# First layer of the small network for two batches at once, late weights split in other steps

**Profile.** One profiled execution on the slowest core, in us unless ns is written; L12 is line 12 of the kernel. 1 busy time (PEld: TensorE's weight loads), 2 busy tenths in 40 slices (PEclk: granted clock), 3 DMA queues, 4 the chain that ended last, 5 costly groups with the idle time before them and its releaser, 6 DMA issues. The chain is left out here.

```text
span 476.0 us, 10807 instructions; the slowest of 8 cores (463.9 to 476.0 us)
## 1 busy us (share of the span) xinstructions
PE 437.2 (92%) x4237; PEld 376.4 (79%) x4237; DVE 316.9 (67%) x667; ACT 211.8 (45%) x463; POOL 123.8 (26%) x206
## 2 busy tenths in 40 slices
PE   7879999999959999999999999998987989987896
PEld 7768788888838888988888788886876868865685
DVE  4698578787734787787877888768422235996322
ACT  5325363664612754637547366471632132304440
POOL 5424133231302432324423223120100012510000
PEclk9979999999985999999999999999998997999999
DMA  6359675684996264564676645647520050000000
GB/s 183 82 120 231 150 208 133 164 220 86 206 252 150 96 158 105 134 188 129 171 234 143 192 102 141 166 122 200 166 79 11 1 198 2 0 2 0 1 1 17
DMA packets 47778, 58.83 MB, mean 124 GB/s; under 512 B 8864, under 2 KB 42352, under 8 KB 47728
## 3 DMA queue, kind: packets, MB, share of 16 engines
q1 hardware_dynamic: 46896, 57.51, 46.5%
q10 hardware_dynamic: 832, 0.63, 0.5%
HBM read 30.28 MB, written 0.20 MB: 64 GB/s over the span
## 5 line engine op out<-in xcount | busy, mean ns | idle before, releaser
L698 DVE TENSOR_REDUCE mx<-psum 100x4 f32<-100x1444 f32 (+1 forms) x72 | 106.6, 1489 | 21.5 <-PE psum L905 21.5
L544 ACT ACTIVATE prob<-psum 120x800 f32<-120x800 f32 (+1 forms) x96 | 75.4, 843 | 26.7 <-PE psum L926 26.7
L926 PE MATMUL psum<-qstack,kstack 128*122 128x200 f32 x384 | 56.6, 284 | 2.7 <-ACT prob L544 1.6
L971 PE MATMUL psum<-e 128*128 128x256 f32 x224 | 54.3, 386 | 0.0
L926 PEld LDWEIGHTS psum<-qstack,kstack 128*122 128x122 f32 x384 | 48.5, 186 | 7.1 <-ACT prob L544 5.4
L857 PE MATMUL psum<-wctx,cparts 128*122 128x256 f32 (+1 forms) x255 | 46.2, 313 | 1.4 <-POOL cparts L237 1.2
L971 PEld LDWEIGHTS psum<-e 128*128 128x128 f32 x224 | 40.5, 190 | 6.6 <-issue 2.1
L857 PE MATMUL psum<-cparts,wctx 128*128 128x362 f32 x180 | 40.7, 361 | 1.7 <-DVE klo L672 1.7
L857 PEld LDWEIGHTS psum<-wctx,cparts 128*122 128x122 f32 x255 | 36.6, 193 | 3.2 <-POOL cparts L237 1.4
L242 DVE SCALAR_TENSOR_TENSOR cparts<-cparts,negupper,ctx 128x362 fp32r<-128x362 f32 x16 | 19.9, 1247 | 25.5 <-ACT cparts L232 25.4
L944 PE MATMUL psum<-prob,v 120*32 120x100 f32 (+1 forms) x1536 | 36.5, 250 | 0.0
(11 more groups left out here) (230 smaller groups left out, 755.1 us busy)
## 6 DMA issues: line engine op xcount, KB each, us to landing
kstack<-khi SPq DMA_DIRECT2D x128, 90.5 KB, 3.3
e<-in_w1T SPq DMA_DIRECT2D x16, 512.0 KB, 4.4
e<-in_w SPq DMA_DIRECT2D x16, 512.0 KB, 6.0
qstack<-qhi SPq DMA_DIRECT2D x128, 50.0 KB, 2.0
kstack<-klo SPq DMA_DIRECT2D x64, 90.5 KB, 2.7
ctx<-in_ctxT SPq DMA_DIRECT2D x15, 361.0 KB, 4.4
qstack<-qlo SPq DMA_DIRECT2D x64, 50.0 KB, 2.1
xs<-in_x SPq DMA_DIRECT2D x1, 800.0 KB
```

Source lines behind the costliest of these rows:

```text
L544: nc.scalar.activation(prob[0:MSIZE[mc], mc, 8 * h:8 * h + 8, :].rearrange("p (g j) s -> p g (j s)", g=2), psum[0:MSIZE[mc], 2 * h:2 * h + ...
L698: nc.vector.reduce_max(mx[:, 8 * c + 2 * q + a:8 * c + 2 * (q + heads):2], psum[0:S, q:q + heads, 0:M], AX.X).then_inc(quad_free, 1)
L926: last = nc.tensor.matmul(bank(2 * h + q // 2, 4 * S, parts=MWIDE)[:, 2 * S * (q % 2):2 * S * (q % 2) + 2 * S], kstack[:, b % 2, h, q, chu ...
L971: last = nc.tensor.matmul(bank(bk, D), e1[:, e % 2, k, 128 * mo:128 * mo + 128], e2[:, e % 2, k, :], start=k == 0, stop=k == 3)
```

**Old kernel.**

- median of 3 executions: 478.9 us (474.58 to 481.22)
- the profiled execution: its time, its span on the slowest core: 477.73 us, 476.0 us
- spans of the 8 cores: 463.9 to 476.0 us
- mean granted TensorE clock of the 8 cores: 0.968 to 0.982
- busy on the slowest core: PE, DVE, ACT, POOL: 437.2 (92%), 316.9 (67%), 211.8 (45%), 123.8 us (26%)
- first layer, L1077: matmul instructions, busy: 256, 34.0 us
- second layer, L1091: matmul instructions, busy: 128, 31.3 us
- first layer's activations, L617: instructions, median of one: 64, 346 ns

**Reference program.**

```python
def _L0_xattn_ref(x, y, Wq, bq, Wk, bk, Wv, bv, W1, b1, W2, b2):     # 16 heads of 16
    ...
    out = jnp.einsum('bhnm,bmhd->bnhd', attn, v).reshape(B, N, 256)
    h = jax.nn.relu(out @ W1 + b1)          # 256 -> 512: the small network's first layer
    return h @ W2 + b2                      # 512 -> 256: its second layer
...
x = x + tanh(g_xattn[0]) * _L0_xattn_ref(_layernorm(x), ctx, ...)
x = x + tanh(g_ffn[0])   * _L0_ffn_ref(_layernorm(x), ...)    # normalises q over all 16 batches
x = x + tanh(g_xattn[1]) * _L1_xattn_ref(_layernorm(x), ctx, ...)   # 8 heads of 64; late weights Wk1, Wv1
x = x + tanh(g_ffn[1])   * _L1_ffn_ref(_layernorm(x), w1, w2)       # linear experts, summed over all
```

**Patch.** The first layer of batches t - 1 and t is computed in one go in the even steps (t odd, up to t = 13): the turned outputs of both stand side by side in oT, so each matmul has 200 moving columns, and the 512 outputs go half to bank 7 and half to bank 6. Odd steps have no first layer. Batches 14 and 15 go alone as before. The second layer, the norm and the Gram matrix of batch b - 2 are done in step b; step 15 finishes batches 13 and 14, step 16 batch 15. The expert-free steps are 6 and 12 in place of 6 and 11, and the late weights are split in steps 6 and 12 in place of 5 and 8; Wv1 is loaded two steps later. The bias bo1 goes to the buffer of b2.

```diff
-        hT = sb1("hT", [128, 4, S])
+        hT = sb1("hT", [128, 4, 2 * S])
...
+        LAST_PAIRED = B - 3
+        def hidden_of(t):
+            return [t] if t > LAST_PAIRED else [t - 1, t] if t % 2 else []
+        def finished(b):
+            return [b - 2] if 2 <= b < B - 1 else [b - 1] if b >= B - 1 else []
+        def pair_slot(t):
+            return t % 2 if t <= LAST_PAIRED else 0
...
-        HOSTS = [b for b in range(B + 1) if b not in (0, 6, 11)]
+        HOSTS = [b for b in range(B + 1) if b not in (0, 6, 12)]
...
-        LATER_AT = [5, 8]
+        LATER_AT = [6, 12]
...
-                    if b == LATER_AT[0]:
+                    if b == LATER_AT[0] + 1:
                         sp.wait_ge(wparts_ready, 9)
                         load_context_weights(wlate, wstage_loaded[1], Wv1)
... ScalarE
+                        n = S * pair_slot(t)
                         for k in range(2):
-                            last = nc.scalar.activation(oT[:, k, :], bank(7, 2, S)[:, k, :], ACT.Identity, bias=bvs[:, k:k + 1])
+                            last = nc.scalar.activation(oT2[:, k, n:n + S], bank(7, 2, S)[:, k, :], ACT.Identity, bias=bvs[:, k:k + 1])
...
+                    if b == B - 1:
+                        halve_normalised(LAST_PAIRED)
...
+                    if len(hidden_of(t)) == 2:
+                        act.wait_ge(tail_full, tail("hT", t) + 1)
+                        for k in range(2):
+                            last = nc.scalar.activation(hT[:, k, :], bank(7, 2, 2 * S)[:, k, :], ACT.Relu, bias=b1s[:, k:k + 1])
+                        last.then_inc(tail_free, 1)
+                        act.wait_ge(h2_full, (t + 1) // 2)
+                        for k in range(2):
+                            last = nc.scalar.activation(hT[:, 2 + k, :], bank(6, 2, 2 * S)[:, k, :], ACT.Relu, bias=b1s[:, 2 + k:3 + k])
+                        last.then_inc(h2_free, 1)
... VectorE
+                    if b == B - 1:
+                        add_mlp(LAST_PAIRED)
... TensorE
+                    def second_layer(batches):
+                        for u in batches:
+                            open_tail("y", u)
+                            need(pe, h2_free, (min(t, LAST_PAIRED) + 1) // 2)
+                            for k in range(4):
+                                last = nc.tensor.matmul(bank(7, D, parts=S), hT[:, k, S * pair_slot(u):S * pair_slot(u) + S], w2s[:, k, :],
+                                                        start=k == 0, stop=k == 3)
+                            last.then_inc(tail_full, 1)
...
+                    if not hidden_of(t):
+                        second_layer(finished(b))
+                    if len(hidden_of(t)) == 2:
...
+                        open_tail("hT")
+                        for half, done in ((0, tail_full), (1, h2_full)):
+                            for mo in range(2 * half, 2 * half + 2):
+                                for k in range(2):
+                                    last = nc.tensor.matmul(bank(7 - half, 2, 2 * S)[:, mo % 2, :], w1s[:, k, 128 * mo:128 * mo + 128],
+                                                            oT2[:, k, :], start=k == 0, stop=k == 1)
+                            last.then_inc(done, 1)
                     if peak:
                         scores(b + 1, 3)
...
+                    if hidden_of(t):
+                        second_layer(finished(b))
                     if b == B - 1:
                         values(b)
+                        gram_of(LAST_PAIRED)
```

More of the change, by code:

```diff
@@ L67, in program @@
         bvs = sb("bvs", [128, 2])
-        b1s = sb("b1s", [128, 4]); b2b = sb("b2b", [S, D]); bo1b = sb("bo1b", [S, D])
+        b1s = sb("b1s", [128, 4]); b2b = sb("b2b", [S, D]); bo1b = b2b
         gb2 = sb("gb2", [S, D]); gbo = sb("gbo", [S, D])
@@ L129, in program @@
         quad_full = sem("quad_full"); quad_free = sem("quad_free"); m_full = sem("m_full"); m_free = sem("m_free")
-        o_full = sem("o_full"); o_free = sem("o_free")
+        o_full = sem("o_full"); o_free = sem("o_free"); h2_full = sem("h2_full"); h2_free = sem("h2_free")
         tail_full = sem("tail_full"); tail_free = sem("tail_free")
@@ L146, in need @@
                 eng.wait_ge(s, value)
-        TAIL = ["nat", "oT", "hT", "y", "gram"]
         OWN_AT = {B - 3: 0, B - 2: 1}
-        OWN_TAIL = TAIL[:4] + ["x2T", "down", "qf", "gram"]
+        LAST_PAIRED = B - 3
[5 more added lines that the diff above has]
+            return t % 2 if t <= LAST_PAIRED else 0
+        TAIL = []
+        for b in range(1, B + 1):
+            t = b - 1
+            if b == B - 1:
+                TAIL.append(("y", LAST_PAIRED))
+            TAIL += [("nat", t), ("oT", t)]
+            if hidden_of(t):
+                TAIL.append(("hT", t))
+            TAIL += [("y", u) for u in finished(b)]
+            if b == B - 1:
+                TAIL.append(("gram", LAST_PAIRED))
+            if t in OWN_AT:
+                TAIL += [(name, t) for name in ("x2T", "down", "qf")]
+            TAIL += [("gram", u) for u in finished(b)]
         def stages(b):
             return [0 <= b + i < B for i in (0, 1, 2, 3, -1)]
-        HOSTS = [b for b in range(B + 1) if b not in (0, 6, 11)]
+        HOSTS = [b for b in range(B + 1) if b not in (0, 6, 12)]
         LATE = range(len(HOSTS), B)
@@ L193, in tail @@
         def tail(name, t):
-            before = sum(u < t for u in OWN_AT)
-            return t * len(TAIL) + before * (len(OWN_TAIL) - len(TAIL)) + (OWN_TAIL if t in OWN_AT else TAIL).index(name)
+            return TAIL.index((name, t))
+        oT2 = oT[:].rearrange("p a s -> p (a s)").rearrange("p (k n) -> p k n", k=2)
         STEPS = range(1, B + 1)
@@ L351, in _ @@
                     if b == 6:
+                        sp.wait_ge(consts_ready, 3)
                         sp.dma_start(bo1b[:], bo1.partition_broadcast(S)).then_inc(bo1_loaded, 16)
@@ L429, in root2, with sum_normalised @@
                     nc.gpsimd.tensor_tensor(rstd[:, 1, :], vare[:, 1, :], half[0:S, :], ALU.pow).then_inc(ln2_rstd, 1)
+                def sum_normalised(t):
+                    pool.wait_ge(xl2_ready, t + 1)
+                    pool.wait_ge(xsum_done, t + 1)
+                    nc.gpsimd.tensor_tensor(xsum[:], xsum[:], xl[:, 1, :], ALU.add).then_inc(xsum_done, 1)
                 def bias_residual(b):
@@ L470, in _ @@
                         bias_residual(b + 2)
-                    if finish:
-                        root2(b - 1)
+                    if b == B - 1:
+                        root2(LAST_PAIRED)
+                        sum_normalised(LAST_PAIRED)
+                    for u in finished(b):
+                        root2(u)
                     if prepare:
                         root1(b + 3)
[L475 to L478, removed]
+                    for u in finished(b):
+                        sum_normalised(u)
                     if prepare:
@@ L545, in exponentials, with halve_normalised @@
                                              psum[0:MSIZE[mc], 2 * h:2 * h + 2, 0:4 * S], ACT.Exp, scale=D0 ** -0.5).then_inc(st_free[h], 1)
+                def halve_normalised(t):
+                    act.wait_ge(xl2_ready, t + 1)
+                    nc.scalar.activation(xh[:], xl[:, 1, :], ACT.Copy, scale=0.5).then_inc(xh_ready, 1)
+                    if t < NB:
+                        nc.scalar.activation(xown[:, t, :], xl[:, 1, :], ACT.Copy, scale=0.5).then_inc(xown_ready, 1)
                 def drain_own_keys(i, *tiles):
@@ L613, in _ @@
                         exponentials(b, 1)
-                    if finish:
+                    if len(hidden_of(t)) == 1:
                         act.wait_ge(tail_full, tail("hT", t) + 1)
                         for k in range(4):
-                            last = nc.scalar.activation(hT[:, k, :], bank(7, 4, S)[:, k, :], ACT.Relu, bias=b1s[:, k:k + 1])
+                            last = nc.scalar.activation(hT[:, k, 0:S], bank(7, 4, S)[:, k, :], ACT.Relu, bias=b1s[:, k:k + 1])
                         last.then_inc(tail_free, 1)
+                    if len(hidden_of(t)) == 2:
[7 more added lines that the diff above has]
+                        last.then_inc(h2_free, 1)
                     if b == B - 1:
@@ L634, in _ @@
                         round_keys(b + 2, 1)
[L635 to L639, removed]
+                    for u in finished(b):
+                        halve_normalised(u)
                     if attend and b < B - 1:
@@ L724, in _, with add_mlp, remainder, add_gram @@
                 nc.vector.memset(kstack[96:128, 0, :, :, :].bitcast(F32), -1.0).then_inc(minus_ready[0], 1)
+                def add_mlp(t):
+                    if t == 0:
+                        dve.wait_ge(loaded, NLOADED)
+                    dve.wait_ge(tail_full, tail("y", t) + 1)
+                    dve.wait_ge(biased, t + 1)
```

(66 more changed lines are left out.)

**Forecast.** It took TensorE to set the pace in the 16 steps. From 478.9 us, less 8.5 for seven pairs, plus 1.5 for maxima, less 0.5 for expert-free steps, plus 1 for DMA and 1 for step 15: 473.4, predicted 473, between 466 and 480.

**After the run.** The kernel now needs 1.3% more time.

| | before | after |
|---|---|---|
| median of 5 executions | 478.9 us (474.58 to 481.22) | 484.61 us (481.26 to 486.34) |
| ratio, 95% interval | | 1.0128, 1.0084 to 1.0171 |
| profiled execution: time, slowest core's span | 477.73, 476.0 us | 484.61, 482.9 us |
| spans of the 8 cores in it | 463.9 to 476.0 us | 474.8 to 482.9 us |
| first layer's matmul instructions | 256 | 144 |

The change made the kernel slower, by 1.3%. The page after, of its slowest core, core 0: the clock row of the slices.

The account below looks back on a forecast made before the run.

Parts of the forecast that it names:

- TensorE sets the pace, and work taken from it shortens the step nearly one for one: In the 16 steps: TensorE is busy 19.67 of 20.00 us in a common step, VectorE 16.17 us.
- 1.5 us of waits: Odd steps, which lose a first layer: row maxima on VectorE begin to show, 0.2 us each, about 1.5 us in all.
- 0.5 us given back: Expert-free steps 6 and 12: they now carry a first layer, which gives back perhaps 0.5 us.
- 16 instructions of 200 columns take 2.70 us where two first layers took 3.92 us: 1.22 us less for a pair: First layer of paired batches: scaled by columns, 0.169 us per instruction; 8.5 us saved for seven pairs.
- Step 15 costs 1 us more: Step 15: finishes two batches, and ScalarE must halve batch 13's norm between two blocks of exponentials; 1 us lost.
- What the delay takes from one end it gives at the other: Both ends of the pipeline: not stated in the prediction; second layer, norms and Gram products "keep their sizes and only move".
- A wait for DMA in step 5 takes 1 us of the gain: At 131 to 143 us: DMA is 94% busy, a transfer sets that time, and 1 us won before is lost.
- The strongest way to the other side: TensorE waits 1 us a step for 16 steps, losing more clock; 487 us; chance 0.06 of slower by over 2%.

**Why the prediction was wrong.**

It said 473 us, 466 to 480, faster; measured were 484.61 us, a ratio of 1.0128 (1.0084 to 1.0171).

**The main cause.** The second layer and all behind it come a step later, so step 15 finishes two batches, and this end of the pipeline lost the most. On an undisturbed core (463.9 us before, 475.2 after) the stretch from step 15 to the end of the pipeline grew from 43.60 to 51.32 us, 7.7 of the 11.3 us lost; over the eight cores its median rose from 45.2 to 51.7 us. With the later finish alone, without any pairing, that stretch took 51.18 us, the kernel 484.11 us, a ratio of 1.0114 (1.0038 to 1.0189), and the fastest core 468.6 us (median) where 463.2 stood: 5.4 of the 12 us that the whole change cost it. The other 6.6 us, by difference, came with the pairing, which was meant to pay for this. It took 0.4 us more for each pair of steps in place of 1.2 us less, 3.7 us in steps 2 to 14 together, and step 1 took 21.5 us where the later finish alone took 19.0. The late weights had no part that shows: moved alone they gave a ratio of 0.9983 (0.9953 to 1.0014).

Point by point:

- *TensorE sets the pace, and work taken from it shortens the step nearly one for one.* This is the step that failed. A step that lost a first layer of 1.96 us got 0.55 us shorter (20.34 to 19.79). The seven pairs were to save 8.5 us, less 1.5 us of waits and plus 0.5 us given back; steps 2 to 14 took 3.7 us more. The four row maxima of a step, 1.66 us each, alternate on VectorE with the four blocks of scores on TensorE, because both use the same PSUM banks, and the transposed scores are written to those banks as well. TensorE at 98% busy hid that this chain was nearly as long as its own work beside it: from the third block of scores to the transposed scores 5.13 us went by before the change (97.99 to 103.12), and still 4.71 us (98.53 to 103.24) without the first layer. Without a first layer in it TensorE waited 1.03 us more for the last maximum; the prediction took 0.2 us. With the maxima over half of the columns that wait shrank to 0.28 us, with 0.38 us more for VectorE behind it, yet a pair of steps was only 0.03 us shorter than without pairing (39.95 against 39.98 us).
- *16 instructions of 200 columns take 2.70 us where two first layers took 3.92 us: 1.22 us less for a pair.* The mechanism was right, the size was off. The wide first layer takes 80.52 - 77.62 = 2.90 us, 1.02 us less. And part of the price of a first layer was that of its place between two blocks of 32-row scores, which stays when it is gone. In the odd steps the second layer stands there now and takes 1.90 us (98.88 to 100.78) in place of 1.55 (101.57 to 103.12, before). The sum of a pair, from the traces: -1.96 for the first layer that the odd step lost, +0.94 for the wider one in the even step (2.90 - 1.96), +0.35 for the second layer and +1.03 for the wait give +0.36 us, measured +0.36 to +0.38.
- *Step 15 costs 1 us more.* It cost 7.7 us with what follows, on an undisturbed core. Of this 4.5 us are work and waits: the second layer of batch 13 and its wait take 2.55 us (338.12 to 340.67), its Gram products and their wait 1.62 us (354.64 to 356.26), and the wait for the block of exponentials was 1.70 us in place of 1.40. The prediction put 1 us on all of this. The other 3.2 us are clock, for which it put nothing. TensorE was busy 2.25 of 4 us, and then the clock was 0.66 for 5 us: 0.89 us more for the first layer of batch 14 and 0.76 us more for the expert's product. Another drop, to 0.57 from 363 to 367 us, cost 1.2 us in ten instructions (2.97 in place of 1.74 us) and 0.3 us in the four ahead of them. How much clock goes differs from core to core: this core lost none in the stretch before the change, while five others were 3.4 to 6.8 us at the lower level; after it all eight were, 3.4 to 13.7 us. The Trainium skill, Perfetto Trace Analysis, Matmul Optimizations, says that the matmul engine scales its power with its utilization, so that matmuls should run back to back. The trace agrees in part: each of these drops came behind waits, but the same 1.40 us wait before the change was followed by a drop on three cores of eight.
- *What the delay takes from one end it gives at the other.* This was not said but assumed, for the sum counts nothing for it. Step 1, which has no batch to finish now, should have paid for step 15. It went from 20.0 to 19.03 us with the later finish alone, waiting 1.02 us for the maxima, and to 21.5 us in the whole change, where it lost the first layer as well: it waited 1.82 and 1.03 us, and the clock was 0.75 from 57 to 62 us and 0.57 from 62 to 67 us. This was no accident of one core. In the profiled executions of the changed kernel, of the one with the late weights put back and of the one with the second finish in step 13, all 24 cores lost clock near 60 us; of the 24 cores of the kernel before, of the later finish alone and of the late weights alone none did. With the maxima over half of the columns, where these waits are shorter, two of the changed kernel's eight did.
- *A wait for DMA in step 5 takes 1 us of the gain.* It took none. Each kernel that ran shows this wait on some of its cores, from nothing to 11.4 us, and not on the same ones. It is the largest part of the 13 us by which the slowest core of the kernel before lies above its fastest (medians 476 and 463 us). The fastest core lost 12 us by the change (463.2 to 475.2 us, medians of executions), the kernel as a whole only 5.7 (478.9 to 484.61 us): about half of the loss did not reach the slowest core. In the profiled execution of the changed kernel the wait was at most 1.4 us, in those of the other kernels with pairs at most 7.7 us; why it was shorter was not tried.
- *The strongest way to the other side: waits and clock of uneven steps and of step 15, 487 us.* Waits of about 1 us in every odd step, double waits in step 15 and the clock lost behind them all came, and the time went that way, to 484.61 us; the largest part lay in step 15 and not in each step. The range of 466 to 480 us left no room for it.

That the second finish costs that much does not lie in its place alone. Put in step 13 in place of step 15, it made that step 26.97 us long where 20.34 stood: 2.27 us of TensorE work and 3.79 us of waits, and the kernel took 486.36 us. Its steps run from TensorE to VectorE, GpSimd, VectorE, ScalarE, VectorE and back, each held in an order of instructions that also serves the current batch. Which single link could be loosened was not tried.

**What to carry to other kernels.**

Before work is taken off the busiest engine, add up the longest chain that runs through the next one, between the two places where it is waited for; an engine 98% busy may hide one of nearly the same length, and then an uneven spread of work over steps loses where an even one was free. A software pipeline made one step deeper moves a step's finish from the filling end, where it may have been free, to the draining end, where it is not: price both ends. The price of a group of instructions in a trace includes what stands around it; read it at two places with different neighbours before scaling it by columns. Where a trace is read on one core, look at the same stretch on the others: how long the clock stays down differs between cores that do the same work.

**What was not expected of the hardware.**

- Sixteen instructions of 100 columns take 1.96 us between two blocks of 32-row matmuls, and 1.70 (357.80 to 359.50 us before the change) or 1.78 us (339.23 to 341.01) with 128-row ones on both sides; the second layer's eight of 256 columns take 1.90 us between 32-row blocks and 1.55 (101.57 to 103.12) or 1.62 us (360.86 to 362.48) with 128-row ones on both sides. The Trainium skill, TensorEngine Tiling (Array Packing), Key Properties, says that "Changing tiling mode (not just tile) drains the TensorE"; the trace agrees, with 0.2 to 0.35 us for the change to and fro. How much of it falls on each side was not taken apart.
- A stretch of 4 us in which TensorE was busy 2.25 us was followed by 5 us at a granted clock of 0.66. Before the change, in step 15, the same instructions with the same wait of 1.40 us kept TensorE busy 2.55 of 4 us on cores 0, 1, 4, 5 and 7; the clock fell behind them on cores 1, 4 and 7 and stayed at 1.00 on cores 0 and 5.
